# Graph attention on eight cores: the float16 probabilities made by a VectorE cast instead of a second exponential

## The chip, the cores and the metric

The kernel runs on one Trainium2 chip as one program on all 8 cores; each core has its own inputs and writes its own 512 rows of the result. The metric is device time in microseconds of the slowest core. A core has TensorE (PE; its weight loads are shown apart as PEld), VectorE (DVE), ScalarE (ACT), GpSimd (POOL) and SyncE (SP, which here only issues DMAs). Each engine works through its own list of instructions in order and waits on semaphores for the others.

## The reference

The whole computation is two layers over N = 4096 nodes of 128 features with a 4096 x 4096 adjacency matrix: a graph attention with additive scores, a mixture of expert MLPs, a second graph attention with queries and keys, and a causal self-attention with a gated MLP, each added to x. The change is in the second graph attention (2 heads of 64):

```python
q = (x @ Wq).reshape(N, HEADS, DH)      # likewise k, v
scores = jnp.einsum('nhd,mhd->hnm', q * SCALE, k)
scores = jnp.where(adj[None, :, :] > 0, scores, NEG_INF)
attn = jax.nn.softmax(scores, axis=-1)
sat = jnp.einsum('hnm,mhd->nhd', attn, v).reshape(N, V_DIM)
out = jnp.concatenate([sat[:SIZE_U] @ weightr, sat[SIZE_U:] @ weightd], axis=0)
out = jax.nn.leaky_relu(out + bias, negative_slope=0.01)
```

## The kernel before

Every core computes this attention for all 4096 queries, in `stage_graph_attention`. The queries go in 8 **chunks** of 512 columns. In a chunk there are 64 **units** (U): 2 heads times 32 tiles of 128 keys. A unit is one 128 x 512 tile of scores, keys on partitions, queries along the columns; unit n of the whole stage is c * 64 + u, 512 in all.

What happens to one unit:

- *scores* (PE, lines 1304 to 1309): two float16 matmuls with high and low parts of keys and queries, and four that add the mask tile NM, into one of two PSUM tiles `pt`. The scores of unit n wait for both exponentials of unit n - 2.
- *exponentials* (ACT): line 1242 writes the probabilities in float32 to `Pr` (4 slots, PSL), line 1245 reads the same PSUM tile again and writes them in float16 to `Ph` (7 slots, HSL), the high part. The first waits until the low part of unit n - 4 is made, the second until the tails of unit n - 7 are done.
- *low* (GpSimd line 1133 or VectorE line 1212): `Pl = Pr - Ph` in float16. Every third unit (POOL_EVERY = 3) goes to VectorE, 176 in all, the other 336 to GpSimd.
- *values* (PE, line 1319): one matmul of `Ph` with the high and low parts of V into `poA`.
- *tails* (PE, lines 1332 to 1335): four narrow matmuls of `Pl` and `Ph` into `poB`; the last releases the slots of `Ph` and `Pl` (`used`).

While chunk c runs, VectorE prepares chunk c + 1: 16 *conversions* (line 927) turn 128 x 1024 integers of the adjacency matrix into a bfloat16 mask, from one buffer that SP refills by a 512 KB DMA after each; 32 *maxima* (line 1152, an instruction that adds the mask to 128 x 1024 scores in PSUM, takes the row maximum, and is followed by a read of its accumulator); after the last maximum of a head four small instructions on 4 columns (lines 1157 to 1163, among them a float32 to float16 cast on line 1161); two *rows* (lines 1170, 1171). At the end of a head come the *sums* (line 1248 on ACT, 1232 on VectorE), the *output* (PE lines 1288, 1290; VectorE 1181, 1182) and, once a chunk, four *output sums* of 128 x 512 (lines 1190 to 1197) and statistics for the next layer norm. The PSUM tile `pm` for maxima, rows and outputs has two slots. The last chunk has no successor and so no maxima and conversions.

The order is written out by `schedule()`: each step has a position in units, and the sorted list is walked by VectorE, ACT and PE, each taking its own kinds. Scores of unit u stand at t0 + u, values at u + 3.4 (LAG = 3), the low part at u + 1.3, tails for all units at least 3.3 positions old at turns that lie 3.625 apart. At each such turn two maxima stand at 0.05 and 1.15 after the turn, and a conversion at 1.125 after it. GpSimd takes the low parts in order of units.

Before and after this stage, the same kernel has the first graph attention (`stage_gat`, where GpSimd adds masks), the MLPs, layer norms and the self-attention. None of them is touched.

Of the kernel before, what the change touches and what calls it, by code (L numbers as in the profile page):

```python
# [27 lines left out]
NC = N // CW  # L28
# [849 lines left out]
def stage_graph_attention(k, a):  # L878
# [14 lines left out]
    BR = 96 + 1  # L893
    POOL_EVERY = 3
    PP = 4
    with ExitStack() as outer:
# [144 lines left out]
        with ExitStack() as ctx:  # L1041
# [18 lines left out]
            def schedule():  # L1060
# [4 lines left out]
                for c in range(NC):  # L1065
                    t0 = c * U
                    for u in range(U):
                        at += [(t0 + u, "scores", c, u), (t0 + u + 1.3, "low", c, u), (t0 + u + LAG + 0.4, "values", c, u)]
                    ends = [t0 + (h + 1) * NT - 1 + LAG + 0.45 for h in range(H)]
# [37 lines left out]
            mcol, lone_in = k.sem("ga_mcol"), k.sem("ga_lone_in")  # L1107
            trans, probs, highs, used = k.sem("ga_trans"), k.sem("ga_probs_done"), k.sem("ga_highs"), k.sem("ga_probs_used")
            on_pool = [u for u in range(U) if u % POOL_EVERY]
            lows_pool, lows_dve = k.sem("ga_lows_pool"), k.sem("ga_lows_dve")  # L1110
            out_done, moved_a, moved_b = k.sem("ga_out"), k.sem("ga_moved_a"), k.sem("ga_moved_b")
            steps = k.sem("ga_steps")

            def low_done(c, u):

                before = sum(1 for x in on_pool if x <= u)
                return (lows_pool, c * len(on_pool) + before) if u in on_pool else (lows_dve, c * (U - len(on_pool)) + u + 1 - before)

            with nc.Block() as block:
# [5 lines left out]
                @block.gpsimd  # L1125
                def _(pool):
                    for c in range(NC):
                        for u in on_pool:
                            n = c * U + u

                            pool.wait_ge(highs, n + 1)
                            pool.wait_ge(probs, n + 1)
                            pool.tensor_tensor(Pl[:, n % HSL], Pr[:, n % PSL], Ph[:, n % HSL], ALU.subtract).then_inc(lows_pool, 1)  # L1133

                @block.vector
                def _(dve):
# [67 lines left out]

                    def low(c, u):

                        n = c * U + u
                        if u in on_pool:
                            return
                        dve.wait_ge(highs, n + 1)  # L1210
                        dve.wait_ge(probs, n + 1)
                        dve.tensor_tensor(Pl[:, n % HSL], Pr[:, n % PSL], Ph[:, n % HSL], ALU.subtract).then_inc(lows_dve, 1)  # L1212

                    dve.memset(poB[:], 0.0).then_inc(moved_b, 1)
                    for what, c, i in plan:
                        if what == "convert":
                            convert(c, i)
                        elif what == "max":
                            maximum(c, *i)
                        elif what == "row":  # L1220
                            row(c, i)
                        elif what == "output":
                            output(c, i)
                        elif what == "add_output":
                            add_output(c, i)
                        elif what == "stats":
                            chunk_stats(c)
                        elif what == "low":
                            low(c, i)
                        elif what == "sums_out":  # L1230
                            dve.wait_ge(out_done, c * H + i + 1)
                            dve.tensor_copy(uB[:], poB[:]).then_inc(moved_b, 1)  # L1232

                @block.scalar
                def _(act):
                    for what, c, i in plan:
                        if what == "scores":
                            n = c * U + i
                            act.wait_ge(trans, n + 1)
                            if n >= PSL:  # L1240
                                act.wait_ge(*low_done(*divmod(n - PSL, U)))
                            nc.scalar.activation(Pr[:, n % PSL], pt[:, n % 2], ACT.Exp).then_inc(probs, 1)  # L1242
                            if n >= HSL:
                                act.wait_ge(used, n + 1 - HSL)
                            nc.scalar.activation(Ph[:, n % HSL], pt[:, n % 2], ACT.Exp).then_inc(highs, 1)  # L1245
                        elif what == "sums_out":
                            act.wait_ge(out_done, c * H + i + 1)
                            nc.scalar.activation(uA[:], poA[:], ACT.Copy).then_inc(moved_a, 1)

                @block.tensor  # L1250
                def _(pe):
# [42 lines left out]
                    def scores(c, u):  # L1294

                        n, h, j = c * U + u, u // NT, u % NT
                        if n >= 2:
                            pe.wait_ge(probs, n - 1)
                            pe.wait_ge(highs, n - 1)
                        if j == 0:  # L1300
# [12 lines left out]
                    def values(c, u):  # L1313

                        n, h, j = c * U + u, u // NT, u % NT
                        pe.wait_ge(highs, n + 1)
                        if j == 0 and c + h > 0:
# [4 lines left out]
                    def tails(c, first, end):  # L1322

                        for u in range(first, end):
                            n, h, j = c * U + u, u // NT, u % NT
                            pe.wait_ge(*low_done(c, u))
                            if j == 0:
# [768 lines left out]
```

## Time and profile before

| what | us |
|---|---|
| runs of the kernel before (median; lowest, highest of 3) | 1942.3 (1940.58, 1971.77) |
| the profiled execution: its own time | 1950.13 |
| its span, slowest core (core 2) | 1948.3 |
| spans of the eight cores | 1929.4 to 1948.3 |
| busy in the span: PE, DVE, ACT, POOL | 1660.6, 1473.0, 1058.5, 1020.1 |

The profile is that of core 2. A span runs from the first to the last instruction; the execution's own time is a little longer. PE's busy time is that of pipelined matmuls whose ends are modelled, so a matmul of 0.38 us is followed by the next one after 0.21, and a PE that looks full may still stand still between groups. "issue" is a wait for which the profile shows no releaser.

### The profile page before, as it was taken

To read this page: it belongs to the slowest core of one execution; us is meant where nothing else is said; L and a number is where in the kernel's file an instruction comes from. 1 tells how busy PE (TensorE), PEld (TensorE's weight loads), DVE (VectorE), ACT (ScalarE), POOL (GpSimd) and SP (SyncE) were. 2 spreads that over 40 slices of the span, in tenths; PEclk is the share of its full clock that TensorE was granted. 3 is DMA by queue.
4 is the path that set the end of the run, shared out by engine and by line. 5 is a ranking of instruction groups with operands and counts; after the bars stand their busy time and mean duration, and the time that the engine had idled before them with its cause. 6 is when DMAs were issued, how large, how long until landed. Compare 5 with 4: busy or idle time off the path is not lost. (4 is left out here: it accounts for less than half of the span.)

```text
span 1948.3 us, 36636 instructions; the slowest of 8 cores (1929.4 to 1948.3 us)
## 1 busy us (share of the span) xinstructions
PE 1660.6 (85%) x13628; PEld 1046.4 (54%) x13628; DVE 1473.0 (76%) x2807; ACT 1058.5 (54%) x1903; POOL 1020.1 (52%) x842
## 2 busy tenths in 40 slices
PE   3688888888997849999999999999997689999992
PEld 3587888878544414444444444444444346666661
DVE  4688888996556687787878787878624688888875
ACT  0244444445584607767676767676775535444551
POOL 0387777886342005545545555555553436666670
PEclk9888888998798859999999999999998879999995
DMA  6455555540002303232323232323100400000000
GB/s 201 160 163 165 165 163 160 171 129 22 1 1 69 127 7 109 77 99 77 104 75 105 77 99 74 101 77 98 44 2 26 104 4 1 1 1 1 2 1 10
DMA packets 49895, 149.63 MB, mean 77 GB/s; under 512 B 10165, under 2 KB 14293, under 8 KB 49590
## 3 DMA queue, kind: packets, MB, share of 16 engines
q1 hardware_dynamic: 49142, 145.72, 24.7%
q8 instruction: 109, 1.79, 0.4%
q0 software_dynamic: 576, 1.57, 0.3%
q14 instruction: 68, 0.56, 0.1%
HBM read 141.86 MB, written 0.26 MB: 73 GB/s over the span
## 5 line engine op out<-in xcount | busy, mean ns | idle before, releaser
L1133 POOL TENSOR_TENSOR ga_probs_lo<-ga_probs,ga_probs_hi 128x512 f16<-128x512 f32 x336 | 401.0, 1207 | 462.0 <-ACT ga_probs_hi L1245 462.0
L1242 ACT ACTIVATE ga_probs<-ga_pt 128x512 f32<-128x512 f32 x512 | 306.8, 599 | 248.2 <-PE ga_pt L1309 245.5
L369 POOL TENSOR_TENSOR gat_logits<-gat_logits,gat_nm 128x512 f32<-128x512 f32 x240 | 323.0, 1379 | 113.7 <-DVE gat_logits L407 113.7
L1152 DVE CUSTOM_DVE_ANT_0 ga_junk<-ga_pm,ga_nm 128x1024 bf16<-128x1024 f32 x256 | 311.6, 1217 | 48.8 <-PE ga_pm L1264 43.2
L1245 ACT ACTIVATE ga_probs_hi<-ga_pt 128x512 f16<-128x512 f32 x512 | 306.2, 598 | 0.9 <-PE ga_poB L1335 0.9
L1603 POOL TENSOR_TENSOR sa_probs_lo<-sa_probs 128x1024 f16<-128x1024 f32 (+2 forms) x192 | 216.7, 1142 | 140.4 <-ACT sa_probs L1729 139.9
L510 PE MATMUL gat_po<-gat_V,gat_probs 128*128 128x129 f32 x2048 | 277.9, 292 | 0.4 <-ACT gat_probs L467 0.4
L467 ACT ACTIVATE gat_probs<-gat_logits,gat_f2s 128x512 f32<-128x512 f32 x256 | 182.5, 721 | 157.9 <-PE gat_po L510 78.0
L510 PEld LDWEIGHTS gat_po<-gat_V,gat_probs 128*128 128x128 f32 x2048 | 256.6, 203 | 3.0 <-ACT gat_probs L467 2.2
L1729 ACT ACTIVATE sa_probs<-sa_pt 128x1024 f32<-128x1024 f32 (+15 forms) x256 | 159.6, 624 | 177.9 <-PE sa_pt L1674 176.4
L1309 PEld LDWEIGHTS ga_pt<-identb,ga_nm 128*128 128x128 bf16 x2048 | 158.8, 98 | 123.2 <-issue 1.7
L1304 PE MATMUL ga_pt<-ga_qA,ga_kA 128*128 128x512 f16 x512 | 195.2, 381 | 17.5 <-ACT ga_probs_hi L1245 16.5
L407 DVE SCALAR_TENSOR_TENSOR gat_logits<-gat_pr,gat_f2s,gat_rows 128x512 f32<-128x512 f32 x256 | 180.5, 737 | 25.4 <-ACT gat_rows L459 23.6
L1309 PE MATMUL ga_pt<-identb,ga_nm 128*128 128x128 bf16 x2048 | 198.6, 219 | 0.0
L1306 PE MATMUL ga_pt<-ga_qB,ga_kB 66*128 66x512 f16 x512 | 195.8, 382 | 0.0
L1319 PE MATMUL ga_poA<-ga_probs_hi,ga_V 128*128 128x512 f16 x512 | 194.8, 381 | 0.7 <-ACT ga_probs_hi L1245 0.5
L1212 DVE TENSOR_TENSOR ga_probs_lo<-ga_probs,ga_probs_hi 128x512 f16<-128x512 f32 x176 | 131.1, 745 | 70.3 <-ACT ga_probs_hi L1245 70.0
L927 DVE TENSOR_SCALAR ga_nm<-ga_adj 128x1024 bf16<-128x1024 int32 x128 | 105.9, 827 | 54.4 <-DMA ga_adj<-in_adj 41.6
L564 DVE TENSOR_SCALAR gat_nm<-gat_adj 128x1024 bf16<-128x1024 int32 x128 | 135.2, 1059 | 12.7 <-DMA gat_adj<-in_adjT 12.7
L1332 PE MATMUL ga_poB<-ga_probs_lo,ga_V 128*32 128x512 f16 x1024 | 138.2, 384 | 2.6 <-DVE ga_uB L1232 1.7
L1334 PE MATMUL ga_poB<-ga_probs_lo,ga_V 128*1 128x512 f16 x512 | 135.6, 380 | 0.0
L1335 PE MATMUL ga_poB<-ga_probs_hi,ga_V 128*1 128x512 f16 x512 | 135.6, 380 | 0.0
(314 smaller groups left out, 2976.7 us busy)
## 6 DMA issues: line engine op xcount, KB each, us to landing
gat_adj<-in_adjT SPq DMA_DIRECT2D x128, 512.0 KB, 5.0
ga_adj<-in_adj SPq DMA_DIRECT2D x128, 512.0 KB, 3.8
in2T<-in_inlayer2T SPq DMA_DIRECT2D x1, 2048.0 KB, 11.9
sa_KS<-sa_khi SPq DMA_DIRECT2D x16, 128.0 KB, 2.8
sa_QS<-sa_qhi POOLq DMA_DIRECT2D x8, 128.0 KB, 3.8
sa_KS<-sa_klo SPq DMA_DIRECT2D x8, 128.0 KB, 2.6
sa_causA<-in_causal_rows SPq DMA_DIRECT2D x1, 512.0 KB
sa_QS<-sa_qlo POOLq DMA_DIRECT2D x4, 128.0 KB, 4.1
```

Source lines behind the costliest of these rows:

```text
L369: pool.tensor_tensor(L[:, u % LS], L[:, u % LS], NM[:, c % 2, j], ALU.add).then_inc(masked_pool, 1)
L467: nc.scalar.activation(Pr[:, u % PSL], L[:, u % LS], ACT.Exp, bias=g.f2s[:, 0, j:j + 1]).then_inc(probs, 1)
L510: mm = nc.tensor.matmul(po[:, c % 2, t, 0:D + 1], Pr[:, u % PSL, t * P:(t + 1) * P], g.V[:, j, :], start=(j == 0 and t % 2 == 0), stop=Fal ...
L1133: pool.tensor_tensor(Pl[:, n % HSL], Pr[:, n % PSL], Ph[:, n % HSL], ALU.subtract).then_inc(lows_pool, 1)
L1152: dve.tensor_tensor_reduce(junk[:], pm[:, i % 2], NM[c % 2][:, q // 4, keys], 1.0, -2 * BIG, ALU.add, ALU.max, mx[:, h, q // 4, q % 4:q % ...
L1242: nc.scalar.activation(Pr[:, n % PSL], pt[:, n % 2], ACT.Exp).then_inc(probs, 1)
L1245: nc.scalar.activation(Ph[:, n % HSL], pt[:, n % 2], ACT.Exp).then_inc(highs, 1)
L1304: nc.tensor.matmul(pt[:, n % 2], kA[:, h, j * P:(j + 1) * P], qA[:, h, queries], start=True, stop=False, skip_group_check=True)
L1306: nc.tensor.matmul(pt[:, n % 2], kB[:, h, j * P:(j + 1) * P], qB[:, h, queries], start=False, stop=False, skip_group_check=True)
L1309: mm = nc.tensor.matmul(pt[:, n % 2, t * P:(t + 1) * P], NM[c % 2][:, t, j * P:(j + 1) * P], k.identb[:], start=False, stop=(t == CT - 1), ...
L1319: nc.tensor.matmul(poA[:], V[:, j, h, 0:2 * DH], Ph[:, n % HSL], start=(j == 0), stop=(j == NT - 1), skip_group_check=True)
L1603: eng.tensor_tensor(Pl[:, u % PSL, :, o:OWN], Pr[:, u % PSL, :, o:OWN], high(u, o), ALU.subtract).then_inc(done, 1)
```

## The change

Two things change in the stage. The float16 probabilities of every unit are written by VectorE as a copy (a cast) of the float32 ones in SBUF, and ACT's second exponential goes. The low parts are all formed by GpSimd, and VectorE's third of them goes. A function `cast(n)` says which units are cast; it is true for all. The cast stands in VectorE's list at position u + 1.1, where the low part stood at u + 1.3. The waits follow: the cast waits for the unit's float32 probabilities and for the tails of unit n - 7; GpSimd and PE's values wait for the cast; the scores of unit n wait only for the float32 exponential of unit n - 2; ACT's exponential of unit n waits for GpSimd's low part of unit n - 4.

```diff
-                        at += [(t0 + u, "scores", c, u), (t0 + u + 1.3, "low", c, u), (t0 + u + LAG + 0.4, "values", c, u)]
+                        at += [(t0 + u, "scores", c, u), (t0 + u + 1.1, "high", c, u), (t0 + u + LAG + 0.4, "values", c, u)]
...
+            def cast(n):
+
+                return True
+
+            def high_done(n):
+
+                before = sum(1 for x in range(n + 1) if cast(x))
+                return (highs_dve, before) if cast(n) else (highs_act, n + 1 - before)
...
-                    for c in range(NC):
-                        for u in on_pool:
-                            n = c * U + u
-
-                            pool.wait_ge(highs, n + 1)
-                            pool.wait_ge(probs, n + 1)
-                            pool.tensor_tensor(Pl[:, n % HSL], Pr[:, n % PSL], Ph[:, n % HSL], ALU.subtract).then_inc(lows_pool, 1)
+                    for n in range(NC * U):
+                        pool.wait_ge(*high_done(n))
+                        pool.wait_ge(probs, n + 1)
+                        pool.tensor_tensor(Pl[:, n % HSL], Pr[:, n % PSL], Ph[:, n % HSL], ALU.subtract).then_inc(lows, 1)
...
-                    def low(c, u):
-
-                        n = c * U + u
-                        if u in on_pool:
-                            return
-                        dve.wait_ge(highs, n + 1)
-                        dve.wait_ge(probs, n + 1)
-                        dve.tensor_tensor(Pl[:, n % HSL], Pr[:, n % PSL], Ph[:, n % HSL], ALU.subtract).then_inc(lows_dve, 1)
+                    def high(n):
+
+                        if cast(n):
+                            dve.wait_ge(probs, n + 1)
+                            if n >= HSL:
+                                dve.wait_ge(used, n + 1 - HSL)
+                            dve.tensor_copy(Ph[:, n % HSL], Pr[:, n % PSL]).then_inc(highs_dve, 1)
...
                             if n >= PSL:
-                                act.wait_ge(*low_done(*divmod(n - PSL, U)))
+                                act.wait_ge(lows, n - PSL + 1)
                             nc.scalar.activation(Pr[:, n % PSL], pt[:, n % 2], ACT.Exp).then_inc(probs, 1)
-                            if n >= HSL:
-                                act.wait_ge(used, n + 1 - HSL)
-                            nc.scalar.activation(Ph[:, n % HSL], pt[:, n % 2], ACT.Exp).then_inc(highs, 1)
+                            if not cast(n):
+                                if n >= HSL:
+                                    act.wait_ge(used, n + 1 - HSL)
+                                nc.scalar.activation(Ph[:, n % HSL], pt[:, n % 2], ACT.Exp).then_inc(highs_act, 1)
...
                         if n >= 2:
                             pe.wait_ge(probs, n - 1)
-                            pe.wait_ge(highs, n - 1)
+                            if not cast(n - 2):
+                                pe.wait_ge(*high_done(n - 2))
...
-                        pe.wait_ge(highs, n + 1)
+                        pe.wait_ge(*high_done(n))
...
-                            pe.wait_ge(*low_done(c, u))
+                            pe.wait_ge(lows, n + 1)
```

## Rows read from the trace of the kernel before

**Rows 1.** Windows: length, busy us of each engine, PEclk granted, DMA share, GB/s.

```profile
150.00:200.00 50.00, 42.30 (x408) 40.24 (x408) 44.17 (x67) 22.73 (x33) 40.13 (x31) 0.90 0.52 164
917.00:1013.00 96.00, 92.90 (x820) 44.37 (x824) 77.62 (x128) 67.89 (x131) 51.18 (x43) 1.00 0.31 89
1401.00:1484.00 83.00, 80.70 (x724) 41.04 (x721) 22.87 (x36) 65.68 (x128) 45.80 (x41) 1.00 0.01 1
```

**Rows 2.** GpSimd's line 1133: count, min/median/max ns, first and last start in us.

```profile
L1133 POOL TENSOR_TENSOR ga_probs_lo<-ga_probs,ga_probs_hi x336: 1150/1159/1702, 733.2 to 1485.5; 128x512 f16<-128x512 f32 x168
```

**Rows 3.** Timeline, 1100.3 to 1103.3 us: start, duration, instruction, [idle before <-releaser].

```profile
1100.31 0.59 ACT L1245 ACTIVATE ga_probs_hi<-ga_pt 128x512 f16<-128x512 f32 x1
...
1100.97 2.27 POOL L1133 TENSOR_TENSOR ga_probs_lo<-ga_probs,ga_probs_hi 128x512 f16<-128x512 f32 x2 [2.31 <-ACT ga_probs_hi L1245]
1101.04 0.38 PE L1304 MATMUL ga_pt<-ga_qA,ga_kA 128*128 128x512 f16 x1 [0.17 <-ACT ga_probs_hi L1245]
...
1101.26 0.62 ACT L1245 ACTIVATE ga_probs_hi<-ga_pt 128x512 f16<-128x512 f32 x1
...
1101.70 0.38 PE L1319 MATMUL ga_poA<-ga_probs_hi,ga_V 128*128 128x512 f16 x1
...
1102.19 1.08 DVE L1161 CAST ga_ms<-ga_mc 128x4 f16<-128x4 f32 x1
...
1102.99 0.40 PE L1332 MATMUL ga_poB<-ga_probs_lo,ga_V 128*32 128x512 f16 x2
...
1103.21 0.38 PE L1332 MATMUL ga_poB<-ga_probs_lo,ga_V 128*32 128x512 f16 x2
```

**Rows 4.** Waits, 830 to 1490 us: waiter <- releaser: total us, times, longest.

```profile
PEld ga_pt L1304 <- issue: 86.8, 207, 0.8
...
PE ga_pt L1304 <- ACT ga_probs_hi L1245: 13.8, 79, 0.2
...
DVE ga_qB L1171 <- PE ga_pm L1273: 12.9, 6, 2.2
...
DVE ga_uB L1232 <- PE ga_poB L1355: 6.0, 3, 2.7
```

**Rows 5.** Groups by line, 830 to 1490 us: busy us, mean ns | idle before.

```profile
L1245 ACT ACTIVATE ga_probs_hi<-ga_pt 128x512 f16<-128x512 f32 x444 | 265.5, 598 | 0.9 <-PE ga_poB L1335 0.9
...
L1288 PE MATMUL ga_pm<-ga_We,ga_uA 128*128 128x129 f32 x112 | 22.0, 277 | 0.0
L1290 PE MATMUL ga_pm<-ga_We,ga_uB 97*128 97x129 f32 x112 | 21.7, 274 | 0.0
```

**Rows 6.** Window of one chunk, line 1212 alone: length, DVE busy.

```profile
917.00:1013.00 96.00, 16.60 (x22) 1.00 0.31 89
```

**Rows 7.** The same view of four lines of VectorE.

```profile
L1550 DVE CAST sa_causAb<-sa_causA x1: 683/683/683, 1542.8 to 1542.8; 128x1024 bf16<-128x1024 f32 x1
...
L1161 DVE CAST ga_ms<-ga_mc x16: 171/174/1086, 724.8 to 1392.4; 128x4 f16<-128x4 f32 x16
...
L927 DVE TENSOR_SCALAR ga_nm<-ga_adj x128: 668/693/1587, 629.0 to 1385.2; 128x1024 bf16<-128x1024 int32 x128
...
L1152 DVE CUSTOM_DVE_ANT_0 ga_junk<-ga_pm,ga_nm x256: 1206/1217/1225, 680.6 to 1390.6; 128x1024 bf16<-128x1024 f32 x128
```

**Rows 8.** DMA issues on the page: count, KB each, us to landing.

```profile
ga_adj<-in_adj SPq DMA_DIRECT2D x128, 512.0 KB, 3.8
```

**Rows 9.** Timeline at two places where VectorE and GpSimd meet.

```profile
947.74 0.68 DVE L1212 TENSOR_TENSOR ga_probs_lo<-ga_probs,ga_probs_hi 128x512 f16<-128x512 f32 x1
947.78 1.66 POOL L1133 TENSOR_TENSOR ga_probs_lo<-ga_probs,ga_probs_hi 128x512 f16<-128x512 f32 x1
948.35 1.21 DVE L1152 CUSTOM_DVE_ANT_0 ga_junk<-ga_pm,ga_nm 128x1024 bf16<-128x1024 f32 x1
...
972.99 1.15 POOL L1133 TENSOR_TENSOR ga_probs_lo<-ga_probs,ga_probs_hi 128x512 f16<-128x512 f32 x1 [1.57 <-ACT ga_probs_hi L1245]
973.12 1.57 DVE L1212 TENSOR_TENSOR ga_probs_lo<-ga_probs,ga_probs_hi 128x512 f16<-128x512 f32 x1
```

More of the change, by code:

```diff
@@ L893, in stage_graph_attention @@
     BR = 96 + 1
-    POOL_EVERY = 3
     PP = 4
@@ L1107, in stage_graph_attention @@
             mcol, lone_in = k.sem("ga_mcol"), k.sem("ga_lone_in")
-            trans, probs, highs, used = k.sem("ga_trans"), k.sem("ga_probs_done"), k.sem("ga_highs"), k.sem("ga_probs_used")
-            on_pool = [u for u in range(U) if u % POOL_EVERY]
-            lows_pool, lows_dve = k.sem("ga_lows_pool"), k.sem("ga_lows_dve")
+            trans, probs, used = k.sem("ga_trans"), k.sem("ga_probs_done"), k.sem("ga_probs_used")
+            highs_act, highs_dve = k.sem("ga_highs_act"), k.sem("ga_highs_dve")
+            lows = k.sem("ga_lows")
             out_done, moved_a, moved_b = k.sem("ga_out"), k.sem("ga_moved_a"), k.sem("ga_moved_b")
             steps = k.sem("ga_steps")
-            def low_done(c, u):
-                before = sum(1 for x in on_pool if x <= u)
-                return (lows_pool, c * len(on_pool) + before) if u in on_pool else (lows_dve, c * (U - len(on_pool)) + u + 1 - before)
+            def cast(n):
[3 more added lines that the diff above has]
+                return (highs_dve, before) if cast(n) else (highs_act, n + 1 - before)
             with nc.Block() as block:
@@ L1227, in _ @@
                             chunk_stats(c)
-                        elif what == "low":
-                            low(c, i)
+                        elif what == "high":
+                            high(c * U + i)
                         elif what == "sums_out":
```

## The prediction

> **What bounds the kernel now.** I read the windows first, one chunk at a time. Graph attention forms its low parts from 733.2 to 1485.5 us [rows 2], 39% of the span. A chunk that also prepares its successor (917 to 1013 us; 32 maxima, 16 conversions) lasts 96 us, and the last chunk, without them, 84 us; PE looks 97% busy in both, at a granted clock of 1.00, 2.4 GHz [rows 1].
>
> That PE figure hides idling. In the timeline the four matmul groups of scores and values start 0.22 us apart (three steps from 1101.04 to 1101.70) and a unit's tail takes 0.22, but then PE stands until ACT's second exponential ends [rows 3]. Two of these exponentials start 0.95 us apart, while scores and values alone need 0.88. The waits agree: score weight loads wait 86.8 us as "issue", and 13.8 us of the score matmuls stand on ACT's float16 result directly [rows 4]. So PE's own need is about 5 x 0.215 + 0.5 x 0.22 = 1.19 us a unit, 76 us a chunk, and 82 with the output matmuls (22.0 + 21.7 us in seven chunks [rows 5]): ACT's second exponential is worth up to 14 us a chunk, **if nothing else takes its place**.
>
> **What the change removes.** 512 exponentials of 598 ns on ACT [rows 5], which then has half its work; PE's score wait on them; and VectorE's 176 subtractions (16.6 us a chunk [rows 6]).
>
> **What it adds.** On VectorE 512 casts from float32 to float16, 128x512, each behind a wait for the unit's probabilities and for the tails of seven units back; on GpSimd 176 more subtractions (1159 ns, median [rows 2]). A waiting cast holds up all that stands behind it on VectorE: maxima (PE's pm buffers), conversions (and by them SP's next 512 KB load), rows, sums. PE's values, and then GpSimd and the tails, wait for the cast; ACT's exponential of unit n+4 waits for GpSimd's n. No DMA is added; SP's loads land in 3.8 us [rows 8] where a conversion comes every 5 to 6, so they stay covered.
>
> **Price of a cast.** No such row exists. A cast of 1024 columns in SBUF took 683 ns, one of 4 columns 171 [rows 7]; between them lies 0.43 us, and that I take. One element a cycle, as a 512-column subtraction takes when free, is the upper bound: 0.68 [rows 9].
>
> By itself VectorE still fits: 77.6 busy in the chunk, less 16.6, plus 64 x 0.34 (0.43 less the 0.08 us by which an instruction starts before its predecessor ends [rows 9], rounded down) is 83 us. GpSimd alone fits too: 64 x 1.12 = 72 (two back to back took 2.27 [rows 3]).
>
> **The catch: the two exclude each other.** A subtraction of VectorE that started 0.13 us behind GpSimd's took 1.57 us instead of 0.68 and ended 0.55 after it; GpSimd's, started 0.04 behind VectorE's, took 1.66 and ended 1.02 after it [rows 9]. Conversions reach 1587 ns [rows 7]. Decisive is the tiny cast of line 1161: 1.08 us, from 1102.19 to 1103.27, when GpSimd's pair ended at 1103.24 [rows 3, 7]. A float32 to float16 cast in SBUF does wait. Maxima, with one operand in PSUM, never do (1206 to 1225 ns [rows 7]). The first to start wins, and the loser's first 0.14 us (0.68 less 0.55; 1.16 less 1.02) are hidden. A conversion ends 0.55 after GpSimd too, for its 1024 columns at 693 ns; a cast of half as many columns then needs 0.28.
>
> The Trainium skill, "SBUF — State Buffer", section "Who interferes with whom", has the rule that speaks against this change: a cast in a 2-port mode and GpSimd hold one port pair as an exclusive lock, and the second fully blocks. By whole durations (1.16 + 0.43 + a quarter of 0.69) that is 1.76 us a unit, 113 us a chunk, and the sum below would end at 2064, an estimate. On who waits the trace agrees; on how long, its hidden starts say less.
>
> By the rows, a cast and a subtraction that meet need 0.28 + 1.02 = 1.30. What the two share is then taken per chunk for 64 x 1.30 + 16 x 0.55 (conversions) + 4 x 0.55 (output sums with two SBUF operands) = **94 us if it never rests**, against 96 now: nearly the whole gain is gone before any unevenness.
>
> **The unevenness.** Plan positions give VectorE's order: casts one unit apart; each turn of 3.625 units has one gap with a maximum, one with a conversion and a maximum, the rest empty. I follow five turns of 4 units and three of 3 (29 units). Rules from the rows: a VectorE instruction starts 0.08 before its predecessor's end, GpSimd's next 0.04 before, or 0.08 after the cast that releases it (0.07 behind ACT [rows 3]); a maximum with its read adds 1.14 (1.217 [rows 7], plus 0.08 for the read, less two overlaps), a free cast 0.34, a free conversion 0.61; losers end 0.28 (cast), 0.55 (conversion), 1.02 (GpSimd) after the winner.
>
> Time 0: a cast has just ended with two subtractions owed; the first runs to 1.02, the second starts at 0.98. The maximum ends at 1.14, so the next cast starts at 1.06, **0.08 too late**: it waits until 2.14 and ends at 2.42. The conversion starts at 2.34, before GpSimd is released, and ends at 3.03; GpSimd runs to 4.05, the maximum ends at 4.17, its cast at 4.51. The next cast starts at 4.43, ahead of GpSimd, and ends at 4.85. The fourth starts at 4.77, behind GpSimd's 4.59, waits until 5.87 and ends at 6.15: the state of time 0. A turn of four costs 6.15, one of three 4.85: (5 x 6.15 + 3 x 4.85)/29 = **1.56 us a unit**, against 1.50 now with everything in it.
>
> **Sum.** 54 units of a chunk go this way: 84 us. Sums, outputs, output sums and statistics, worked through likewise, add 4.5 (an estimate: the first 14 units come to 25.4 instead of 21.9, the second head's add 1). The last ten units come to 15.7: two casts with a maximum and its four small instructions, 2 x 2.3; then eight casts, two free, five at 1.30, one behind row and conversion at 3.95. Together 105 us, 9 more than now; seven chunks +63. The last chunk is cast and subtraction alone, 64 x 1.30 + 2.2 and its drain, 87 against 84: +3. Nothing outside the stage changes. +66 on the profiled execution of 1950.1 us (span 1948.3) is 2016; the median of the runs shown lies 7.8 below that execution, so **2008 us**.
>
> **Rivals.**
> - *Even interleaving* (no change): the lost race of 0.08 us is won, or extra work in the gaps lets GpSimd catch up, and a chunk comes to 94 to 100. For it: a turn that begins with nothing owed costs 5.25 by the same rules. Against: the margins are steady, maxima vary by 19 ns. At 96 us it gives 1945. It decides from 101.6 us a chunk downwards (2% of 1942 is 39 us, over seven chunks 5.6 each).
> - *No lock* (faster): the cast leaves GpSimd alone, PE (82) and VectorE (83) set the pace: 7 x 13 less, and 12 in the last chunk (64 x 1.08 + 3 = 72), 1839. Against: the row of line 1161, GpSimd's 1.02, and the conversions. For it only that no cast of this size was seen.
> - *The cast does not run at two elements a cycle*: 0.68 each, no lock. VectorE needs 83 + 64 x 0.26 = 100, plus waits of 16 conversions (0.3 to 0.5 each): 105 to 108 us, so 2008 to 2029, hardly to be told apart by time, but by the cast's duration.
> - *The delay spreads*: VectorE waits for PE (12.9 us for rows, 6.0 for sums in seven chunks [rows 4]) while PE waits for tails that GpSimd owes; each such trip empties both. If each of a chunk's two rows, two sums and two outputs costs one GpSimd subtraction more (1.16), a chunk is 112 us: 2057. A less filled PE can also lose its clock: in the first attention, PE 42 of 50 us busy, 0.90 was granted [rows 1]; 82/0.90 = 91 is still below 105, so that alone costs nothing.
>
> **Chances.** Forecast 0.50 (own range 1975 to 2045), even interleaving 0.22, spread delay 0.13, slow cast 0.08, no lock 0.07. A change of under 2% is about what a measurement of this kernel cannot tell from none. Slower by over 2%: 0.45 of the forecast's 0.50, plus 0.13 and 0.08, is 0.66; within 2%: 0.22 + 0.05 = 0.27; faster 0.07. The range must reach the lock's floor (94 us a chunk gives 1931 with the last chunk's +3, but it always rests somewhere; 95.5 gives 1942) and the spread delay: 1940 to 2060. It leaves out "no lock" and the ends of the others.
>
> **What would show it.** Right: casts bimodal, near 0.4 free and up to 1.4 behind GpSimd, with means of 0.7 or more; GpSimd's subtractions often 1.4 to 1.6; VectorE nearly always busy in the stage; ACT and PE idle on VectorE's casts and GpSimd's subtractions; chunks of some 105 us, the last 87. The race is right if the cast behind the first maximum of a turn is a slow one. Wrong: casts always near 0.4 with GpSimd's mean still 1.2 (no lock), casts always 0.69 (one element a cycle), or chunks at 96 with GpSimd hardly idle (even interleaving).

## The result, and the profile after

The changed kernel takes **2030.97 us** (median of 4 runs, 2028.73 to 2042.89); the kernel before takes 1940.58 and 1942.30 us. The ratio is **1.047 [1.040, 1.054]**, with its 95% interval: slower. Two further runs of before, at 1971.77 and 1977.33 us, had one die at a lower granted clock, and ratios and times leave such runs out, here and below. The profiled execution is the one of 2028.73 us, against 1950.1 us for the profiled one of before.

First the spans and the busy times by engine on the page after:

```profile
span 2026.9 us, 36631 instructions; the slowest of 8 cores (2014.7 to 2026.9 us)
PE 1661.1 (82%) x13628; PEld 1047.0 (52%) x13628; DVE 1725.9 (85%) x3143; ACT 831.3 (41%) x1391; POOL 1291.6 (64%) x1018
```

These shares say little; the stretches of one inner chunk and of the last one say more (columns as in [rows 1]):

```profile
932.00:1040.00 108.00, 93.77 (x819) 45.42 (x817) 105.42 (x171) 39.43 (x66) 84.45 (x64) 1.00 0.26 79
1470.00:1558.00 88.00, 82.19 (x732) 41.79 (x730) 80.16 (x78) 39.25 (x67) 81.33 (x64) 1.00 0.01 1
```

The number to see is VectorE's (third pair): 105.42 of 108 us busy, where it had 77.62 of 96 [rows 1]. ACT has fallen from 67.89 to 39.43, as it should with half its exponentials gone. The granted clock of these stretches is 1.00 as before. It is 0.97 at the least in any chunk of this core and 0.98 in before's, so TensorE's clock does not explain a loss of 11%.

What VectorE is busy with stands in the groups of the page (columns as in [rows 5]) and in the view of the cast's own line, L1211 (count, min/median/max ns; below it, who waited for it, us and times):

```profile
L1133 POOL TENSOR_TENSOR ga_probs_lo<-ga_probs,ga_probs_hi 128x512 f16<-128x512 f32 x512 | 672.3, 1332 | 274.2 <-DVE ga_probs_hi L1211 270.0
L1241 ACT ACTIVATE ga_probs<-ga_pt 128x512 f32<-128x512 f32 x512 | 305.9, 597 | 545.3 <-PE ga_pt L1310 453.9
L1211 DVE CAST ga_probs_hi<-ga_probs 128x512 f16<-128x512 f32 x512 | 404.3, 825 | 7.3 <-ACT ga_probs L1241 4.9
```

```profile
L1211 DVE CAST ga_probs_hi<-ga_probs x512: 401/425/1390, 721.8 to 1559.1; 128x512 f16<-128x512 f32 x171
...
who waited for it (us, times):
  POOL ga_probs_lo L1133: 270.0, 249
```

The median cast takes 425 ns and the mean 825. There are two kinds: of the 512, 273 take 430 ns or less and 214 over 1200, and only 25 lie between. GpSimd's subtraction has a mean of 1332 ns; in before its mean was 1207 and its median 1159 [rows 2]. One turn of the plan shows the pattern, in the timeline of VectorE and GpSimd from 970 to 982 us (columns as in [rows 3]):

```profile
972.60 1.21 DVE L1152 CUSTOM_DVE_ANT_0 ga_junk<-ga_pm,ga_nm 128x1024 bf16<-128x1024 f32 x1
...
973.74 1.35 DVE L1211 CAST ga_probs_hi<-ga_probs 128x512 f16<-128x512 f32 x1
975.01 0.68 DVE L926 TENSOR_SCALAR ga_nm<-ga_adj 128x1024 bf16<-128x1024 int32 x1
975.61 1.21 DVE L1152 CUSTOM_DVE_ANT_0 ga_junk<-ga_pm,ga_nm 128x1024 bf16<-128x1024 f32 x1
...
976.76 0.75 DVE L1211 CAST ga_probs_hi<-ga_probs 128x512 f16<-128x512 f32 x2
...
971.12 3.68 POOL L1133 TENSOR_TENSOR ga_probs_lo<-ga_probs,ga_probs_hi 128x512 f16<-128x512 f32 x3 [0.54 <-DVE ga_probs_hi L1211]
975.17 1.53 POOL L1133 TENSOR_TENSOR ga_probs_lo<-ga_probs,ga_probs_hi 128x512 f16<-128x512 f32 x1 [0.36 <-DVE ga_probs_hi L1211]
```

The maximum at 972.60 ends at 973.81. GpSimd's third subtraction of the row of three is then under way and ends at 974.80; the cast that started at 973.74 ends at 975.09, 0.29 later. GpSimd's next starts at 975.17 behind the conversion of 975.01, takes 1.53 instead of 1.16, and ends 1.01 behind it. The two casts behind the second maximum run free, 0.75 for both.

In the last chunk, where VectorE has little but casts, casts and subtractions take turns. Part of the timeline from 1500 to 1512 us, VectorE above and GpSimd below:

```profile
1498.98 14.36 DVE L1211 CAST ga_probs_hi<-ga_probs 128x512 f16<-128x512 f32 x11
1498.74 14.32 POOL L1133 TENSOR_TENSOR ga_probs_lo<-ga_probs,ga_probs_hi 128x512 f16<-128x512 f32 x11
```

Eleven casts in 14.36 us are 1.31 us each, for a cast that takes 0.42 when free.

Last, the waits from 930 to 1550 us (waiter, releaser, us, times, longest):

```profile
ACT ga_probs L1241 <- PE ga_pt L1310: 292.4, 295, 5.0
POOL ga_probs_lo L1133 <- DVE ga_probs_hi L1211: 119.0, 183, 2.3
ACT ga_probs L1241 <- POOL ga_probs_lo L1133: 73.0, 84, 2.6
PEld ga_pm L1263 <- DVE ga_mx L1152: 47.9, 52, 1.7
PEld ga_poA L1320 <- DVE ga_probs_hi L1211: 40.8, 81, 1.8
PEld ga_poB L1333 <- POOL ga_probs_lo L1133: 33.2, 45, 1.6
...
PEld ga_pt L1305 <- issue: 26.4, 52, 0.8
...
DVE ga_probs_hi L1211 <- ACT ga_probs L1241: 3.9, 14, 0.6
```

The 86.8 us of "issue" at the scores [rows 4] have fallen to 26.4; what ACT's second exponential held up is gone. In its place PE waits for maxima, casts and lows, which all come from VectorE and GpSimd, and ACT in turn waits longest for PE. The last line counts most against a mere lack of buffers: in 620 us VectorE's casts waited 3.9 us for ACT. VectorE is late by itself.

### The profile page after: what moved, and what is told of

Same layout as the page of the kernel before. It is cut to its first block and busy times, and to the rows that moved or that the text cites. A ratio compares the mean times of both kernels' runs of the same rounds, so it can differ in the third digit from the quotient of the medians.

```text
span 2026.9 us, 36631 instructions; the slowest of 8 cores (2014.7 to 2026.9 us)
## 1 busy us (share of the span) xinstructions
PE 1661.1 (82%) x13628; PEld 1047.0 (52%) x13628; DVE 1725.9 (85%) x3143; ACT 831.3 (41%) x1391; POOL 1291.6 (64%) x1018
## 5 line engine op out<-in xcount | busy, mean ns | idle before, releaser
L1133 POOL TENSOR_TENSOR ga_probs_lo<-ga_probs,ga_probs_hi 128x512 f16<-128x512 f32 x512 | 672.3, 1332 | 274.2 <-DVE ga_probs_hi L1211 270.0
L1211 DVE CAST ga_probs_hi<-ga_probs 128x512 f16<-128x512 f32 x512 | 404.3, 825 | 7.3 <-ACT ga_probs L1241 4.9
L1152 DVE CUSTOM_DVE_ANT_0 ga_junk<-ga_pm,ga_nm 128x1024 bf16<-128x1024 f32 x256 | 310.3, 1212 | 5.7 <-DVE ga_mx L1152 5.0
L1333 PE MATMUL ga_poB<-ga_probs_lo,ga_V 128*32 128x512 f16 x1024 | 148.7, 392 | 18.9 <-POOL ga_probs_lo L1133 18.7
L1263 PE MATMUL ga_pm<-ga_kB,ga_qA 64*128 64x512 f16 x256 | 97.9, 411 | 77.8 <-DVE ga_mx L1152 73.5
L1336 PE MATMUL ga_poB<-ga_probs_hi,ga_V 128*1 128x512 f16 x512 | 145.4, 387 | 0.0
L1335 PE MATMUL ga_poB<-ga_probs_lo,ga_V 128*1 128x512 f16 x512 | 145.4, 387 | 0.0
L1747 DVE TENSOR_REDUCE sa_mx<-sa_pm 128x1 f32<-128x512 f32 x192 | 127.3, 685 | 10.9 <-PE sa_pm L1658 7.6
```

Source lines behind the costliest of these rows:

```text
L1152: dve.tensor_tensor_reduce(junk[:], pm[:, i % 2], NM[c % 2][:, q // 4, keys], 1.0, -2 * BIG, ALU.add, ALU.max, mx[:, h, q // 4, q % 4:q % ...
L1211: dve.tensor_copy(Ph[:, n % HSL], Pr[:, n % PSL]).then_inc(highs_dve, 1)
```

## The experiments

A chunk is measured from the start of the float32 exponential of its first unit to that of the next chunk's first (the last one to the last unit's), as a mean over the eight cores, in us. The last column is the median of a kernel's runs, or its one run (single); for before it is the range of its lowest times in the four measurements.

| kernel | chunks 1 to 6 | first | last | time |
|---|---|---|---|---|
| before | 96.0 | 93.3 | 83.9 | 1940.5 to 1949.5 |
| after | 107.2 | 103.1 | 87.8 | 2031.0 |
| e1_no_cast | 95.6 | 93.9 | 83.9 | 1942.9 |
| e2_no_low | 91.3 | 89.1 | 77.9 | 1905.6 (single) |
| e12_idle_low | 106.7 | 102.4 | 84.3 | 2025.3 (single) |
| e4_half | 99.9 | 98.1 | 82.7 | 1976.6 |
| e8_split | 114.0 | 108.6 | 81.4 | 2068.8 (single) |
| e6_late_pool | 107.7 | 103.5 | 89.1 | 2037.6 (single) |
| e10_race | 112.9 | 108.8 | 106.5 | 2091.3 (single) |
| e5_act_copy | 96.5 | 92.5 | 78.1 | 1944.7 |
| e9_act_copy_pool | 92.4 | 90.1 | 78.1 | 1921.0 |

**The theory**: the casts and GpSimd's subtractions exclude each other on the chip, and the waits for that fill VectorE. **Its rivals**: the chain exponential, cast, subtraction, tail has become too long for its buffers; GpSimd is overloaded with half as many subtractions again (512 for 336); VectorE is simply full; and, within the theory, that the race at the maximum decides. A kernel with 6 and 9 slots in place of 4 and 7 (e3_slots) was to test the chain directly. It did not fit into SBUF (4096 B of a partition wanted, 384 B left) and gave no time, so the chain is tested by e12_idle_low.

### e1_no_cast: GpSimd takes all low parts, ACT keeps both exponentials

```diff
             def cast(n):
-                return True
+                return False
```

> One half of the change alone: GpSimd forms all low parts, but ACT's second exponential stays and VectorE casts nothing. Exclusion (the theory of the prediction): without casts the shared resource is taken for 64 x 1.12 + 16 x 0.55 + 2 = 83 us of a chunk, VectorE has 61 us of work, so PE and ACT set the pace as before: chunks 94 to 97 us, the last 84, ratio to before 0.985 to 1.005. Overload (rival: VectorE merely has too much work of its own): the same here. Long chain (rival: a unit's low part comes later, so ACT's four slots run out): all low parts now come from GpSimd, so a part of the loss must show already here: 99 us a chunk or more, ratio 1.01 or more.

Measured: ratio 0.9971 [0.9955, 0.9986], chunks of 95.6 us. GpSimd carries all 512 subtractions here without loss, so the rival of its overload falls. The loss comes with the casts.

### e2_no_low: the casts without any subtraction

```diff
-                    for n in range(NC * U):
-                        pool.wait_ge(*high_done(n))
-                        pool.wait_ge(probs, n + 1)
-                        pool.tensor_tensor(Pl[:, n % HSL], ...
+                    pool.wait_ge(*high_done(NC * U - 1))
...
-                                act.wait_ge(lows, n - PSL + 1)
+                                act.wait_ge(*high_done(n - PSL))
...
-                            pe.wait_ge(lows, n + 1)
+                            pe.wait_ge(*high_done(n))
...
-                            low, high, one = Pl[:, n % HSL], ...
+                            low, high, one = Ph[:, n % HSL], ...
```

> The changed kernel with GpSimd's subtraction left out: the tails take the float16 high part in the place of the low part, and the slots are released by the cast; the numbers of matmuls, exponentials, casts and maxima stay. Exclusion: no cast waits for GpSimd, all 512 take 0.40 to 0.45 us, VectorE's own 83 us and PE's 82 set the pace: chunks 84 to 90 us, some 1860 to 1900 us in all. Overload: the casts may get shorter, but VectorE's work is what bounds, so chunks stay at 100 or more. Long chain: 84 to 90 as well, since the chain ends with the cast; e3_slots parts these two.

Measured: 1905.64 us, chunks of 91.3 and a last one of 77.9. The stretches of one inner chunk and of the last, and the view of the cast's line:

```profile
904.00:995.00 91.00, 90.42 (x819) 44.63 (x816) 79.33 (x170) 39.41 (x66) 0.00 (x0) 1.00 0.31 94
1361.00:1439.00 78.00, 77.98 (x727) 41.97 (x726) 32.38 (x77) 38.86 (x66) 0.00 (x0) 1.00 0.01 1
```

```profile
L1208 DVE CAST ga_probs_hi<-ga_probs x512: 404/421/429, 725.2 to 1440.2; 128x512 f16<-128x512 f32 x171
```

Without GpSimd no cast of 512 takes more than 429 ns. VectorE has the same 170 or 171 instructions as in the stretch of after and needs 79.33 us for them, not 105.42: its own work does not fill even this shorter chunk, and the rival that it is simply full falls. The difference can be had from two lines, the casts alone and the conversions alone (only the VectorE column is left), first of after:

```profile
932.00:1040.00 108.00, 47.05 (x65) 1.00 0.26 79
932.00:1040.00 108.00, 14.56 (x17) 1.00 0.26 79
```

and the same two of this kernel:

```profile
904.00:995.00 91.00, 25.03 (x65) 1.00 0.31 94
904.00:995.00 91.00, 11.03 (x16) 1.00 0.31 94
```

47.05 less 25.03 is 22 us of waiting in the casts; 14.56 less 11.03, less one conversion more, 3 in the conversions. These 25 us are all of VectorE's difference but one (105.42 less 79.33 is 26.09).

The expected chunk, 84 to 90 us, was missed by a little. PE is busy 90.42 of 91 us and 77.98 of 78. Its matmuls wait 0.5 us for another engine in the first of these stretches and nothing in the second (the weight loads 8.5 and 1.5, most of it while earlier matmuls still run). So **PE itself needs 78 us in the last chunk, 1.22 us a unit, and 91 at most in an inner one**, where the prediction read 72 and 82 from the starts of groups in one timeline. A place in the last chunk shows what that left out (PE alone):

```profile
1400.11 0.39 PE L1307 MATMUL ga_pt<-identb,ga_nm 128*128 128x128 bf16 x4
1400.43 0.39 PE L1330 MATMUL ga_poB<-ga_probs_hi,ga_V 128*32 128x512 f16 x2
...
1401.09 0.38 PE L1330 MATMUL ga_poB<-ga_probs_hi,ga_V 128*32 128x512 f16 x2
1401.40 0.39 PE L1317 MATMUL ga_poA<-ga_probs_hi,ga_V 128*128 128x512 f16 x1
```

Inside a kind of work groups start 0.22 us apart; into a row of tails and out of it, 0.32 and 0.31. With a row of tails every three or four units that is some 3 us a chunk, an estimate that accounts for half of the last chunk's 6. About 2 us more are four float32 matmuls of line 1353, 0.5 us apart.

### e12_idle_low: subtractions that nobody waits for

GpSimd makes the 512 subtractions of the same shape from tiles that never change, paced by the casts; PE, ACT and the buffers go as in e2_no_low.

```diff
+                    still = We2[:].rearrange("p a h d -> p (a h d)")[:, 0:CW]
+                    half = V[:].rearrange("p t h d -> p (t h d)")[:, 0:CW]
                     for n in range(NC * U):
+                        if n >= HSL:
+                            pool.wait_ge(lows, n - HSL + 1)
                         pool.wait_ge(*high_done(n))
-                        pool.wait_ge(probs, n + 1)
-                        pool.tensor_tensor(Pl[:, n % HSL], Pr[:, n % PSL], Ph[:, n % HSL], ALU.subtract).then_inc(lows, 1)
+                        pool.tensor_tensor(Pl[:, n % HSL], still, half, ALU.subtract).then_inc(lows, 1)
```

> As e2_no_low (tails on the high part, slots released by the cast), but GpSimd makes its 512 subtractions all the same, one behind each cast, from other operands of the same form (float32 less float16, 128 x 512, float16 out); no engine waits for a result of them. Exclusion: the casts wait for GpSimd as in the changed kernel, about half of them 1.3 us long, VectorE is full again: chunks 102 to 108, the last 84 to 88. Long chain: no chain runs over GpSimd, so chunks stay at the 91 us and 78 us of e2_no_low.

Measured: 2025.28 us, chunks of 106.7. The groups by line from 900 to 1500 us:

```profile
L1136 POOL TENSOR_TENSOR ga_probs_lo<-ga_We,ga_V 128x512 f16<-128x512 f32 x366 | 472.7, 1309 | 131.3 <-DVE ga_probs_hi L1214 131.3
L1214 DVE CAST ga_probs_hi<-ga_probs 128x512 f16<-128x512 f32 x366 | 277.3, 789 | 5.0 <-ACT ga_probs L1244 3.2 <-DVE ga_Z L1185 1.3
```

This is the decisive run. Its only difference from e2_no_low that others can feel is that GpSimd works; no instruction of another engine waits for it, and it reads none of the tiles that the casts read or write. The casts slow from 421 to 789 ns on average all the same, and the chunk from 91.3 to 106.7 us, within 0.5 of after. So in the inner chunks the chain through the lows and the buffers (73.0 us of ACT's waits, 33.2 of PE's in after) goes with the loss and is not its cause. In the last chunk it may hold a part: from its first cast to its last it takes 86.2 us here, 88.6 in after and 78.0 in e2_no_low, so up to 2.4 of those 10.6 us can be the chain's.

The Trainium skill, "SBUF — State Buffer", section "Who interferes with whom", names the resource: one port pair, which a cast in a 2-port mode and GpSimd hold as an exclusive lock. On who waits this run agrees; which wires are shared no run can show.

### e4_half: every second unit cast

```diff
-                return True
+                return n % 2 == 1
```

> The changed kernel, but only odd units are cast on VectorE; even units keep ACT's second exponential. Exclusion: what the two share is taken for 64 x 1.07 + 32 x 0.28 + 16 x 0.55 + 2 = 88 us, VectorE has 61 + 11 = 72 us of its own and waits at about half of its casts, so VectorE is no longer full: chunks 93 to 98, the last 81 to 84, ratio 0.985 to 1.015. Overload, or any cost in proportion to the casts: half of the 11 us lost per chunk: 101 to 102, ratio 1.02 to 1.03.

Measured: ratio 1.021 [1.012, 1.031], chunks of 99.9 us. Exclusion was expected to give 93 to 98, and a cost in proportion to the casts 101 to 102; it came out between. The stretch of a chunk, then waits from 830 to 1510 us:

```profile
910.00:1010.00 100.00, 92.19 (x798) 44.12 (x798) 83.15 (x132) 51.96 (x96) 78.22 (x63) 0.98 0.27 85
```

```profile
DVE ga_probs_hi L1211 <- ACT ga_probs L1241: 63.8, 47, 2.9
...
PEld ga_pm L1263 <- DVE ga_mx L1152: 28.9, 49, 2.6
```

VectorE is busy 83 of 100 us here and the kernel is still slower. So "VectorE is full" is not needed for a loss. The reading, which no run tests by itself: VectorE works in order, so a cast that waits (119 of 256 take over 500 ns; the mean is 752) delays the maximum behind it, PE's weight loads wait for that (28.9 us, where before has 9.0 in 660 us), and then VectorE's casts wait for ACT (63.8 us). Half the casts cost about a third of the loss (3.9 of 11.3 us a chunk).

### e8_split: every third low part back on VectorE

The new list leaves GpSimd the two thirds that it had before; VectorE makes the casts and the other third.

```diff
+            on_pool = [u for u in range(U) if u % 3]
...
-                    for n in range(NC * U):
+                    for n in [c * U + u for c in range(NC) for u in on_pool]:
...
+                        elif what == "low" and i not in on_pool:
+                            n = c * U + i
+                            dve.wait_ge(*high_done(n))
+                            dve.tensor_tensor(Pl[:, n % HSL], Pr[:, n % PSL], Ph[:, n % HSL], ALU.subtract).then_inc(lows_dve, 1)
...
```

> The changed kernel with the other half undone: all units are cast on VectorE, but every third low part is VectorE's again, as before. Exclusion: VectorE has 83 + 22 x 0.61 = 96 us of its own and still waits at those casts behind which GpSimd works, fewer than now: chunks 105 to 113. Overload (the 107 us are VectorE's own work): 107 + 13 = 120 or more.

Measured: 2068.84 us, chunks of 114.0, a last one of 81.4: just above the 105 to 113 expected by the exclusion and below the 120 of the overload. The casts meet GpSimd less often (86 of 512 over 500 ns, mean 576, on the slowest core), but VectorE has the subtractions on top. A stretch of 110 us:

```profile
950.00:1060.00 110.00, 93.60 (x782) 44.95 (x780) 108.39 (x188) 38.25 (x64) 54.12 (x41) 0.97 0.23 73
```

VectorE 108.39 of 110: here it is its own work and the meetings together. Where VectorE has no maxima and conversions, in the last chunk, the split is better than after (81.4 against 87.8).

### e6_late_pool and e10_race: is it the race?

The prediction gave the loss to a race lost by 0.08 us. After shows that the race is real. Over the eight cores, the cast with the first maximum of a turn just before it (672 of them outside the first chunk) took 1.28 us on average, 93% of them over 0.5; the cast behind a conversion and the second maximum (528) 0.415, none over 0.5. Two kernels try to let VectorE win it. The first puts a one-column memset ahead of each subtraction, the second makes GpSimd wait for its own end and the memset as well:

```diff
+                        pool.memset(tick[:, n % 16:n % 16 + 1], 0.0)
                         pool.tensor_tensor(Pl[:, n % HSL], Pr[:, n % PSL], Ph[:, n % HSL], ALU.subtract).then_inc(lows, 1)
```

```diff
+                        if n:
+                            pool.wait_ge(lows, n)
+                        pool.memset(tick[:, n % 16:n % 16 + 1], 0.0).then_inc(ticked, 1)
                         pool.wait_ge(*high_done(n))
                         pool.wait_ge(probs, n + 1)
+                        pool.wait_ge(ticked, n + 1)
```

> The changed kernel with a memset of one column ahead of every subtraction of GpSimd, so that GpSimd's next subtraction starts later than the cast that stands behind a maximum. By the prediction's words that the lost race of 0.08 us decides, the cast behind the first maximum of a turn is now free, a wait of 0.94 us a turn goes, and chunks fall to about 95. By the sum of what the two share (a turn of four holds four subtractions of 1.02, four casts of 0.28 and a conversion of 0.55, 5.75 of its 6.15 us) the wait only moves to the conversion behind that cast: chunks stay at 105 to 112.

> The changed kernel, with GpSimd made to wait for the end of its own last subtraction, then to write one column, and only then to start the next subtraction, some 0.2 us later than now; e6_late_pool moved it by 0.05 us only, too little to lose against a cast that starts 0.04 to 0.05 us after the end of a subtraction. If the lost race decides, the casts behind the first maximum of a turn are now mostly free and chunks fall towards 95 us. If what the two share decides, those casts are free, but the conversions and casts behind them wait in their place, and chunks stay at 106 us or grow up to 115 by GpSimd's own delay.

Measured, e6_late_pool: 2037.6 us, chunks of 107.7, the same 233 slow casts on the slowest core. The memset took 98 ns in the median, up to 627 behind a cast, and moved a subtraction that follows another by some 0.04 us only: the race was not moved, and this run says nothing on it.

Measured, e10_race: 2091.32 us, chunks of 112.9, the last 106.5. Part of its timeline from 1002 to 1008 us:

```profile
1002.74 1.21 DVE L1158 CUSTOM_DVE_ANT_0 ga_junk<-ga_pm,ga_nm 128x1024 bf16<-128x1024 f32 x1
...
1003.88 0.58 DVE L1217 CAST ga_probs_hi<-ga_probs 128x512 f16<-128x512 f32 x1
...
1003.02 1.15 POOL L1139 TENSOR_TENSOR ga_probs_lo<-ga_probs,ga_probs_hi 128x512 f16<-128x512 f32 x1 [0.17 <-POOL ga_tick L1135]
1004.24 0.26 POOL L1135 MEMSET ga_tick<- 128x1 f32 x1
1004.67 1.41 POOL L1139 TENSOR_TENSOR ga_probs_lo<-ga_probs,ga_probs_hi 128x512 f16<-128x512 f32 x1 [0.17 <-POOL ga_tick L1135]
```

Now the cast behind the maximum slips in between two subtractions, with a wait of 0.17 us left; casts behind maxima fell from 0.90 to 0.52 us on average (cores 0 and 5). But the conversions rose from 0.88 to 0.98, casts behind casts stayed (0.83, 0.85), and what VectorE's casts and conversions take over their free durations fell only from 25.6 to 21.5 us a chunk (mean of the cores, chunks 1 to 6). GpSimd's own round is now 1.65 us (1003.02 to 1004.67), 106 us a chunk, which is what the last chunk shows. So the delay itself costs more than the race, and this chunk time does not tell what a race won for nothing would be worth; VectorE's 4 us fewer would make it, as an estimate, some 4 of the 11 us lost. Part of what is won at the maxima comes back at the conversions. The value of a better order stays open.

### e5_act_copy and e9_act_copy_pool: what the second exponential was worth

Both make the float16 part on ACT by a copy of the float32 one in SBUF, a unit late, so that PE's scores need not wait for it. The first does so in the kernel before, the second with all lows on GpSimd.

```diff
                             nc.scalar.activation(Pr[:, n % PSL], pt[:, n % 2], ACT.Exp).then_inc(probs, 1)
-                            if n >= HSL:
-                                act.wait_ge(used, n + 1 - HSL)
-                            nc.scalar.activation(Ph[:, n % HSL], pt[:, n % 2], ACT.Exp).then_inc(highs, 1)
+                            for m in ([n - 1] if n >= 1 else []) + ([n] if n == NC * U - 1 else []):
+                                if m >= HSL:
+                                    act.wait_ge(used, m + 1 - HSL)
+                                act.wait_ge(probs, m + 1)
+                                nc.scalar.activation(Ph[:, m % HSL], Pr[:, m % PSL], ACT.Copy).then_inc(highs, 1)
...
                             pe.wait_ge(probs, n - 1)
-                            pe.wait_ge(highs, n - 1)
```

> The kernel before with one edit: ACT's second instruction of a unit copies the float32 probabilities from SBUF to float16, one unit late, instead of a second exponential from PSUM; scores of unit n wait only for the float32 exponential of unit n - 2; low parts are split over GpSimd and VectorE as before. It keeps what the change was after (PE no longer waits for the float16 result) and takes nothing from VectorE. Exclusion: ACT needs 0.6 + 0.72 less overlap, 1.13 us a unit or 72 a chunk, PE 82, so chunks of 86 to 91 us and the last at 75 to 80; 5 to 10 us a chunk less than before, ratio 0.96 to 0.98. If PE's wait on the float16 exponential was worth nothing: 95 to 97 us, ratio 1.00.

> GpSimd forms all low parts as in the changed kernel, VectorE casts nothing, and ACT's second instruction copies the float32 probabilities from SBUF to float16, one unit late, so that the scores wait only for the float32 exponential. Exclusion: VectorE keeps 61 us of work a chunk and can run its maxima ahead; GpSimd and the conversions take 83 us of what they share; ACT about 75; so PE sets the pace, at the 91 us (last chunk 78) that it took without any subtraction: chunks 91 to 94, ratio to before 0.975 to 0.99. If what held e5_act_copy at 96 is not VectorE's subtraction standing between its maxima but something on ACT or PE, chunks stay at 95 to 97 and the ratio at 0.995 to 1.00.

Measured, e5_act_copy: ratio 0.9984 [0.9969, 0.9999]; the last chunk gained 6 us (78.1), the others nothing (96.5), where 86 to 91 was expected: missed. Its waits from 830 to 1490 us, and below them two of before's in the same window:

```profile
DVE ga_probs_lo L1212 <- ACT ga_probs_hi L1247: 126.3, 98, 3.6
PEld ga_pm L1265 <- DVE ga_mx L1152: 41.5, 44, 2.4
PEld ga_pt L1305 <- issue: 30.1, 59, 0.8
PE ga_pm L1265 <- DVE ga_mx L1152: 28.6, 24, 2.1
```

```profile
DVE ga_probs_lo L1212 <- ACT ga_probs_hi L1245: 66.9, 44, 3.3
...
PEld ga_pm L1263 <- DVE ga_mx L1152: 9.0, 16, 1.8
```

PE's "issue" at the scores fell from 86.8 [rows 4] to 30.1. But VectorE's own lows now wait 126.3 us for ACT's later float16, where they waited 66.9, and the maxima stand behind them: PE's weight loads wait 41.5 us for those instead of 9.0.

Measured, e9_act_copy_pool: ratio **0.9893 [0.9869, 0.9917]**, 1921.0 us: 1.1% faster than before. A stretch a little longer than a chunk (67 subtractions), and two of its waits from 830 to 1460 us:

```profile
910.00:1005.00 95.00, 93.72 (x842) 46.47 (x839) 70.51 (x108) 71.17 (x136) 77.39 (x67) 1.00 0.29 92
```

```profile
PEld ga_pm L1264 <- DVE ga_mx L1152: 15.5, 25, 1.3
PEld ga_pt L1304 <- issue: 30.5, 60, 0.8
```

Chunks of 92.4 and 78.1 us lie at PE's need as e2_no_low shows it (91.3 and 77.9). GpSimd takes all lows and VectorE has no low that waits for ACT; alone, the one half gains 0.4 us a chunk (95.6) and the other loses 0.5 (96.5), both together gain 3.6. So the change's aim was sound for these few us; the engine was not: with the same copy on ACT, PE sets the pace again.

## Why the prediction held, and where it did not

- **The price of a cast**: 0.43 was taken, 0.425 is the median; a slow one takes up to 1.39. Both kinds were forecast, and their mean of 0.825 lies over the 0.7 that was to show the forecast right. The slow-cast rival (0.68 each, no lock) falls with the 429 ns of e2_no_low.
- **The exclusion**: shown by e12_idle_low. Meetings go as [rows 9] had it: the timeline's cast ends 0.29 behind GpSimd (0.28 forecast), GpSimd 1.01 behind the conversion (1.02), and the 1.31 us of a pair in the last chunk is the forecast's 1.30. "No lock" falls. So does even interleaving as an outcome, as chunks were 107 us.
- **The chunk**: 105 forecast, 107.2 measured. By its parts, from the end of one cast to that of another over chunks 1 to 6: the first 14 units 26.4 (25.4 forecast), the next 40 65.4 (63.5), the last ten 15.0 (15.7). Most of the 2 us lie in the forty units between; which wait makes them was not found. The last chunk: 87.8 for 87. The rule of the Trainium skill, "SBUF — State Buffer", section "Who interferes with whom", that the second fully blocks, had been put at 113 us by whole durations, an estimate: the measurement lies between, nearer to the rows.
- **The sum** was too small: +66 forecast, +78.6 between the two profiled executions, +84 in the mean of the cores' spans (2021.3 less 1937.1). The stage is 81.4 longer: 9.8 in the first chunk, 6 x 11.3 in the next, 3.9 in the last, where 7 x 9 + 3 stood. The chunk is the term that was mis-sized. From the last exponential on 5.1 us came on top: from its start to the end of the last low 1.9 became 4.9, the drain that the +3 was to hold; ahead of the first exponential 2.2 us less were spent, for which the change gives no reason. Of the 23 us between 2008 and the median, 12.6 are this sum and the rest is the step from a profiled execution to the median: before's lay 7.8 above its median, after's 2.2 below.
- **PE's own need**: the step that failed. 76 + 6 = 82 us were worked out from group starts in one timeline, and the second exponential was called worth "up to 14 us a chunk". The run without lows gives 78 us in a last chunk, where 72 stood, and 91 at most in an inner one: the gain that was there to be had was about 5 us, not 14. The "issue" at the scores misled too, as some 30 of its 86.8 us stay without a second exponential (30.1 in e5_act_copy, 30.5 in e9_act_copy_pool). The "no lock" rival's 1839 rests on the same 82; without any subtraction the kernel takes 1905.6. The wrong 82 did not spoil the forecast only because VectorE and GpSimd, not PE, set the new pace: that was luck.
- **The race**: the forecast turn is seen just so (the first cast slow, the two behind the second maximum free), but its weight as what decides was not borne out: with the casts behind maxima at 0.52 instead of 0.90 us (e10_race) 21.5 of the 25.6 us that VectorE's casts and conversions lose in a chunk remain. What a race won without a delay of GpSimd is worth stays open.
- **The spread of delay** (112 us) did not come; e4_half shows signs of its mechanism, though: VectorE not full, PE waiting for maxima.

## What to carry to other kernels

Before work is moved to an engine with idle time, ask whether it runs there beside its neighbour: where two engines exclude each other their busy times add up, and 64 casts of 0.42 us cost 11 us a chunk that no engine's busy share of before foretold. Test such a suspicion with work that nobody waits for (e12_idle_low): it parts contention from a longer chain in one run. Read an engine's own need from a run in which nothing else holds it, not from the shortest spacing in a timeline.

## What the runs showed of the hardware

A cast of 128x512 float32 to float16 in SBUF on VectorE took 404 to 429 ns with GpSimd idle (e2_no_low) and up to 1390 (after) and 1407 (e12_idle_low) with GpSimd at work, whichever tiles GpSimd read. Even a one-column memset of GpSimd, 88 ns at the least, took up to 627 (e6_late_pool). ACT's copy from SBUF took 631 ns on average (e5_act_copy) where its exponential from PSUM took 598 [rows 5].
